# First attention tiles woven into the last groups of the sublayer before, a new order of the queues ahead of the loop, and one division per tile

## The edit

Queues of all five engines get a new order ahead of the attention's loop. `project_qk(0)` and `project_qk(1)` go up in PE's queue, and tile 0's sixteen banks of scores, with their maxima on DVE, stand between the last groups' work instead of behind it; the PSUM banks that the first tiles use are changed for that. The early queues are changed too: the sums of absolute weights, the weights' rounding, the convolution and the second half's normalisation change places. The context is read by PE from `X`, where it already lies, instead of from two copies that DMAs made for each tile. In the loop, the two divisions per tile become one: eight matmuls with 36 picked columns each, in place of eight with 128, one reciprocal, and one product. The values are copied by one ACT instruction in place of two.

```diff
-        def rotary_pair(j):
-            return 1 if j < 3 else turned_pair(j - 3, 8)
+        def rotary_bank(j):
+            return (0, 4, 4)[j] if j < 3 else 2 + 2 * turned_pair(j - 3, 8)
...
 # SP: order of issues; both kinds of context copies are gone
-            context(0, 0)
-            value_context(0)
-            context(0, 1)
-            context(0, 2)
-            for c in range(2):
-                for b in range(2):
-                    keys(0, c, b)
-                    queries(0, c, b)
+            for b in range(2):
+                keys(0, 0, b)
+                queries(0, 0, b)
+            keys(0, 1, 0)
+            queries(0, 1, 0)
             maxima(0, 0, 0)
+            keys(0, 1, 1)
+            queries(0, 1, 1)
...
 # ACT: the beginning
             absum(0)
+            absum(1)
             round_w(0)
-            absum(1)
             tokens(0)
+            absum(2)
+            round_w(1)
             first_taps(0)
-            absum(2)
             convolved(0, (0,))
-            round_w(1)
             absum(3)
...
 # ACT: the last groups
-            scan_inputs(2)
+            decays(2)
+            scan_copies(2)
+            rounded_z(1)
+            rotary(0)
             exp_dt(3, 0)
             exp_dt(3, 1)
-            rounded_z(1)
...
             tanh_c(3)
             rounded_z(2)
-            rotary(0)
             integers_z(2)
+            rotary(1)
             silu(3)
...
             rounded_z(3)
             integers_z(3)
+            rotary(2)
...
-            rotary(1)
             maxima(0, 0, 0)
-            rotary(2)
...
 # DVE: the new beginning
+            scale_w(0)
+            largest_token(0)
+            norm(1)
+            scale_w(1)
+            round_tokens(0)
+            ternary(0)
+            dve.wait_ge(consts, 4)
+            scaled_input(0)
+            centre_tokens(1)
+            scale_w(2)
+            convolve(0)
+            limits()
+            largest_x(0)
+            ternary(1)
+            largest_token(1)
+            ternary(2)
+            round_tokens(1)
...
 # DVE: the new end of the first sublayer
+            scans(3)
+            maxima(0, 0, 0)
+            gates(3)
+            dve.wait_ge(n_st, 3)
+            dve.wait_ge(x1n_ok, 2)
+            moments(2)
+            maxima(0, 0, 1)
+            maxima(0, 1, 0)
+            largest_z(3)
+            add_output(2)
+            normalise(2)
+            maxima(0, 1, 1)
+            maxima(0, 2, 0)
+            add_output(3)
+            maxima(0, 2, 1)
+            maxima(0, 3, 0)
+            maxima(0, 3, 1)
...
+            def divide(j):
+                dve.wait_ge(nm_full, j + 1)
+                w = ps[:, 7, 0:8 * GRP * (HD + 1)].rearrange("p (n r) -> p n r", r=HD + 1)
+                dve.reciprocal(rec[:], w[:, :, HD]).then_inc(nm_rec, 1)
...
+                dve.tensor_tensor(att.rearrange("p q (n d) -> p (q n) d", d=HD), w[:, :, 0:HD],
+                                  rec[:].rearrange("p (n a) -> p n a", a=1).to_broadcast([P, 32, HD]),
                                   ALU.mult).then_inc(nm_read, 1)
...
 # PE
-                        for k, src in enumerate((x1n, ctxt[slot])):
+                        for k, src in enumerate((x1n, X[:, j])):
...
-            def divide(j, b):
-                take(nm_read, 2 * j + b + 1)
-                pe.wait_ge(o_read, 2 * j + b + 1)
-                for q in range(2):
-                    for hg in range(HG):
-                        n = 2 * q + hg
-                        last = pe.transpose(ps[:, 7, n * P:(n + 1) * P], oS[b][:, hg * D + q * P:hg * D + (q + 1) * P],
-                                            identf[:])
+            def divide(j):
+                take(nm_read, j + 1)
+                pe.wait_ge(o_read, 2 * j + 2)
+                pick = identf[:].rearrange("p (g r) -> p g r", g=GRP)[:, :, 0:HD + 1]
+                for o in range(2):
+                    for q in range(2):
+                        for b in range(2):
+                            n = (4 * q + 2 * b + o) * GRP * (HD + 1)
+                            last = pe.matmul(ps[:, 7, n:n + GRP * (HD + 1)], oS[o][:, b * D + q * P:b * D + (q + 1) * P],
+                                             pick, start=True, stop=True)
                 last.then_inc(nm_full, 1)
...
+            project_b(3, 0)
+            pe.wait_ge(in_att, 64)
+            project_qk(0)
+            project_b(3, 1)
+            project_c(2, 0)
+            back_z(1)
...
+            project_c(3, 1)
+            project_qk(1)
             pe.wait_ge(zq_ok, GT * (NG - 2))
             pe.wait_ge(kone, 32)
...
+            scores(0, 0, 0, 0)
+            back_z(2)
+            tokens_h(3, 0)
+            tokens_h(3, 1)
+            scores(0, 0, 0, 1)
+            scores(0, 0, 1, 0)
+            project_out(2)
+            scores(0, 0, 1, 1)
+            back_z(3)
+            scores(0, 0, 2, 0)
+            project_out(3)
+            project_qk(2)
+            scores(0, 0, 2, 1)
+            maxima(0, 0, 0)
+            scores(0, 0, 3, 0)
+            scores(0, 0, 3, 1)
```

More of the change, by code:

```diff
@@ L162, in decoder @@
                                                                               spare(al, 1)]
-        vst = [dtt[:, 2 * i:2 * i + 2].rearrange("p b (k h d) -> p b k h d", k=2, h=HEADS) for i in range(2)]
+        vst = [dtt[:, 2 * i:2 * i + 2].rearrange("p k (b h d) -> p k b h d", b=2, h=HEADS) for i in range(2)]
         tqk = taps[:, 0:2].rearrange("p n a t -> p n (a t)").rearrange("p n (r t) -> p n r t", r=2)
         rot = [taps[:, 2, 2 * i:2 * i + 2].rearrange("p a t -> p (a t)") for i in range(2)]
-        ctxt = [taps[:, 3, 2 * i:2 * i + 2].rearrange("p a t -> p (a t)") for i in range(2)]
-        ctxv = xmw[:, 3]
         x1n = xmw[:, 2]
@@ L357, in maxima @@
                     m_in[slot][b], 16)
[L359 to L372, removed]
-            context(0, 0)
-            value_context(0)
-            context(0, 1)
-            context(0, 2)
-            for c in range(2):
-                for b in range(2):
-                    keys(0, c, b)
-                    queries(0, c, b)
+            for b in range(2):
[3 more added lines that the diff above has]
+            queries(0, 1, 0)
             maxima(0, 0, 0)
+            keys(0, 1, 1)
+            queries(0, 1, 1)
             def step(i, c, last=9):
-                if last > 3:
-                    context(i, c + 3)
                 maxima(i, c, 1)
-                if last > 1:
-                    value_context(2 * i + c + 1)
                 if last > 2:
@@ L496, in _ @@
             pool.wait_ge(in_att, 64)
[L497 to L509, removed]
+            for j in range(NT):
                 rotate(1, j)
@@ L515, in _ @@
                 split(0, j)
+                if j == 1:
+                    pool.wait_ge(z_ok, CT * HALVES)
+                    for i in range(2):
+                        for k in range(2):
+                            pool.memset(vst[i][:, k, :, :, HD + 1:32], 0.0).then_inc(vpad, 1)
+                            pool.memset(vst[i][:, k, :, :, HD:HD + 1], 1.0).then_inc(vpad, 1)
             pool.wait_ge(in_f[0], 16)
@@ L687, in _ @@
             act.wait_ge(na_ok, 1)
-            scan_inputs(0)
+            decays(0)
+            first_taps(1)
             rounded_x(1, 0)
             rounded_x(1, 1)
-            first_taps(1)
             integers_x(1)
+            scan_copies(0)
+            convolved(1, (0,))
+            convolved(1, (1,))
             exp_dt(1, 0)
             exp_dt(1, 1)
-            convolved(1, (0,))
             ln_dt(1, 0)
@@ L703, in _ @@
             rounded_x(2, 1)
-            integers_x(2)
             silu(0)
             act.preload_act_table_set("natural_log_exp_and_others")
+            integers_x(2)
             rounded_z(0)
-            scan_inputs(1)
-            integers_z(0)
+            decays(1)
+            scan_copies(1)
             exp_dt(2, 0)
             exp_dt(2, 1)
-            residual(1)
             ln_dt(2, 0)
@@ L716, in _ @@
             tanh_c(1)
+            integers_z(0)
             rounded_x(3, 0)
             rounded_x(3, 1)
+            residual(1)
             integers_x(3)
@@ L721, in _ @@
             act.preload_act_table_set("natural_log_exp_and_others")
-            scan_inputs(2)
+            decays(2)
+            scan_copies(2)
+            rounded_z(1)
+            rotary(0)
             exp_dt(3, 0)
             exp_dt(3, 1)
-            rounded_z(1)
             ln_dt(3, 0)
             ln_dt(3, 1)
+            act.preload_act_table(ACT.Exp)
+            tanh_c(2)
+            integers_z(1)
+            decays(3)
             act.preload_act_table_set("silu_and_others")
-            integers_z(1)
-            tanh_c(2)
             silu(2)
-            act.preload_act_table_set("natural_log_exp_and_others")
-            scan_inputs(3)
-            act.preload_act_table_set("silu_and_others")
+            scan_copies(3)
```

(215 more changed lines are left out.)

169 lines of the change are left out of this document (14 added, 155 removed).

## What the kernel has to compute

```python
x = x + _L0_attn_ref(_layernorm(x), ...)            # gated scan, ternary weights
x = x + _L0_xattn_ref(_layernorm(x), ctx_2048, ...) # cross attention, 8 heads of 8 channels
x = x + _L0_ffn_ref(_layernorm(x), ...)             # gated feed-forward in fp8

# the first: bitlinear rounds weights to -1, 0, 1 and each token's channels to 8 bits
xc = depthwise_conv1d(bitlinear(rmsnorm(x), input_proj_w), conv_w, conv_b)
dt = clip(softplus(bitlinear(xc, dt_proj_w)), 0.001, 1.0)
b_t, c_t = split(clip(bitlinear(xc, x_proj_w), -5, 5))
prefix = cumprod(exp(clip(dt * A, -10, 0)))         # over a sequence
y = prefix * cumsum(dt * b_t / prefix_shift) * tanh(c_t)
out = bitlinear(silu(y), out_proj_w)

# the second: sequences are the "channels" (64 = 8 heads x 8), the 256 features the "positions"
q, k, v = Wq @ x + bq, Wk @ c + bk, Wv @ c + bv
q, k = rope(q), rope(k)                             # rotary turn of half of each head
p = softmax(q . k / sqrt(8))
out = Wo @ (p . v) + bo
```

## Where the time went without the edit

| | before |
|---|---|
| time, median of 3 runs | 298.02 us (296.79 to 299.91) |
| the profiled execution, time / span | 297.73 us / 295.9 us |
| busy: PE, DVE, ACT, POOL | 228.9, 232.0, 197.7, 103.6 us |
| DVE reduction of one score bank (L1159), 128 of them | 686 ns mean, 82.2 us in all |
| granted PE clock, 50 to 75 us / 125 to 150 us / 175 to 250 us | 1.00 / 0.57 / 1.00 |

### Its profile

One profiled execution on the slowest core, in us unless ns is written; L12 is line 12 of the kernel. 1 busy time (PEld: TensorE's weight loads), 2 busy tenths in 40 slices (PEclk: granted clock), 3 DMA queues, 4 the chain that ended last, 5 costly groups with the idle time before them and its releaser, 6 DMA issues. The chain is left out here.

```text
span 295.9 us, 5848 instructions
## 1 busy us (share of the span) xinstructions
PE 228.9 (77%) x2090; PEld 122.8 (41%) x2090; DVE 232.0 (78%) x470; ACT 197.7 (67%) x291; POOL 103.6 (35%) x150
## 2 busy tenths in 40 slices
PE   0197467896576856648939999999999989978994
PEld 0153234543345434334222344444444343337993
DVE  4949986988798999985747698989898889445653
ACT  2549035459898997844117698888888878873562
POOL 6972991000050001274644080817263920020000
PEclk9997959999997999775555799999999999999999
DMA  7950000029004100001110111111111110000111
GB/s 224 400 184 1 0 0 2 1 70 355 0 3 144 54 0 20 0 4 47 27 50 20 38 59 39 54 46 54 44 53 44 45 37 21 3 0 2 35 55 53
DMA packets 14899, 16.96 MB, mean 57 GB/s; under 512 B 2569, under 2 KB 12953, under 8 KB 14873
## 3 DMA queue, kind: packets, MB, share of 16 engines
q1 hardware_dynamic: 14872, 16.62, 17.3%
HBM read 10.17 MB, written 1.05 MB: 38 GB/s over the span
## 5 line engine op out<-in xcount | busy, mean ns | idle before, releaser
L1159 DVE TENSOR_REDUCE mx<-ps 128x2 f16<-128x512 f32 x128 | 82.2, 686 | 13.4 <-PE ps L1584 11.5
L1584 PE MATMUL ps<-xpp 32*128 32x256 f16 x256 | 43.3, 302 | 4.5 <-DVE mx L1159 3.2
L768 ACT ACTIVATE xc<-ps 128x1024 f32<-128x1024 f32 x32 | 32.6, 1019 | 11.7 <-PE ps L1615 11.6
L479 POOL TENSOR_TENSOR taps<-taps,ropet 128x512 f32<-128x512 f32 x16 | 21.0, 1315 | 52.9 <-ACT taps L659 52.9
L1615 PE MATMUL ps<-xpp 32*128 32x256 f16 x256 | 27.2, 288 | 4.7 <-DMA xpp<-xpp 4.6
L1338 PE MATMUL ps<-W,xq 128*128 128x512 bf16 x96 | 23.9, 392 | 4.4 <-DVE dtt L977 2.8
L1632 PE MATMUL ps<-xc,dtt 128*32 128x256 f32 x256 | 22.2, 421 | 1.0 <-ACT cc L774 0.6
L1584 PEld LDWEIGHTS ps<-xpp 32*128 32x128 f16 x256 | 12.4, 95 | 19.3 <-DVE mx L1159 16.8
L768 ACT ACTIVATE pp<-ps 128x1024 f32<-128x1024 f32 x16 | 16.3, 1025 | 4.4 <-PE ps L1615 4.4
L768 ACT ACTIVATE al<-ps 128x1024 f32<-128x1024 f32 x16 | 16.2, 1014 | 3.0 <-PE ps L1615 2.8
L1270 DVE TENSOR_TENSOR uu<-ps,uu 128x1024 fp8e4<-128x1024 f32 x8 | 9.8, 1224 | 9.3 <-ACT uu L835 6.6
(11 more groups left out here) (173 smaller groups left out, 568.5 us busy)
## 6 DMA issues: line engine op xcount, KB each, us to landing
xpp<-xpp SPq DMA_DIRECT2D x96, 32.0 KB, 1.9
W<-w_x SPq DMA_DIRECT2D x1, 2048.0 KB, 12.3
W<-w_gate SPq DMA_DIRECT2D x1, 2048.0 KB, 7.6
X<-x_in SPq DMA_DIRECT2D x2, 512.0 KB, 4.5
W<-w_dt SPq DMA_DIRECT2D x1, 1024.0 KB, 7.7
W<-w_lin SPq DMA_DIRECT2D x1, 1024.0 KB, 10.1
X<-ctx_in SPq DMA_DIRECT2D x1, 1024.0 KB, 5.5
taps<-X SPq DMA_DIRECT2D x8, 128.0 KB, 2.0
```

Of the source, the lines that this page charges most:

```text
L479: pool.tensor_tensor(tqk[:, n], tqk[:, n], ropet[:], ALU.mult).then_inc(qk_add[n], 1)
L768: act.activation(pt[2 * u + q], ps[:, p:p + 2, :], ACT.Exp).then_inc(e_ok, 1)
L1159: dve.tensor_reduce(mx[b][:, hg, :, 2 * pair + e], ps[:, e, :].rearrange("p (q k) -> p q k", q=2), AX, ALU.max, negate=True).then_inc(s_re ...
L1584: yield pe.matmul(ps[:, g % 2, q * D:(q + 1) * D], qst[slot][head, b, hg, q * P:(q + 1) * P], kst[slot][head, b, hg, :], start=True, stop= ...
```

## Timing with the edit

Change in run time: +3.6%.

The changed kernel takes 310.07 us (median of 4 runs, 306.06 to 312.79) where the kernel before took 297.85 us beside it (4 runs, 296.79 to 299.91): it is some 12 us slower. The longest run, 312.79 us, counts as a slow one, and over the means of the others the ratio is 1.0357 with an interval of 1.0238 to 1.0476. It is also the profiled execution, with a span of 311.0 us, so the trace shows the loss about 2.7 us too large.

What follows compares the result with a forecast made beforehand. Engines waiting for one another bound the start, no full engine the passage to attention, PE the loop; 4 + 7.5 + 4 = 15.5 us off 298 gives 282.5, predicted as 283 us, 8 times in 10 between 275 and 292.

Steps and rivals of the forecast that it cites:

- the start's order: Ahead of the first group's maxima: of ACT's 5.99 us standing still some 4 go, and the sublayer hands them on.
- the weaving and the passage: Passage to attention, 125 to 150 us: reductions between the last groups shorten DVE's waits of 3.98 and 3.90 us; 7.5 us.
- the division in the loop: PE, per tile: 36 columns for 128 save 0.6 of 1.3 us, weight loads staying; 4 us over seven tiles.
- The way to the other side: Woven queues block at tile 0's scores: 6 us lost there, 4 at the start, 4 won in the loop; 304 us.
- the context's copies were not waited for: In the loop: nothing waited for the context's DMA copies, so dropping them counts for nothing.

## Looking back

### Why the prediction was wrong

**The outcome and its main cause.** The kernel became 12 us slower (310.07 us for 297.85) because of the new division in the loop. With the two divisions of before put back, and all else as changed, it took 299.13 us, so the division costs 10.9 us; with the new division alone put into the kernel before, that took 309.52 us beside 298.01, 11.5 us more. Forecast were 283 us, between 275 and 292, from three gains of 4, 7.5 and 4 us. By medians of runs with parts put back, the three are:

| part | forecast | measured | how |
|---|---|---|---|
| the start's order | -4 | +4.8 | 299.13 - 294.30, old division in both |
| the weaving and the passage | -7.5 | -3.7 | 294.30 - 298.01 |
| the division in the loop | -4 | +10.9 | 310.07 - 299.13 |

**The division: wrong in sign.** The step that failed was to price an f32 matmul by its columns: "with 36 columns for 128 I take 0.6 of the 1.3 us as saved". The kernel's transposes of f32 tiles run as one instruction each, 273 ns, with a load of 140 ns. The matmuls with the picked columns run as two each, of about 280 ns, with two loads of 192 ns. Eight of them are sixteen on PE, and take 1.98 us where the two divisions took 1.32, and PE is the fullest engine of the loop. Nothing was gained by fewer columns, since at 36 and at 128 columns one instruction lasts the same, and the next starts about 0.11 us after it either way. The trace of before showed the doubling, in rows that the prediction did not read. The values are weighed with f32 matmuls, four at a time in the source, and a row of them there has eight:

```profile
189.29 0.64 PE L1632 MATMUL ps<-xc,dtt 128*32 128x256 f32 x8
```

The Trainium skill states, on the page "TensorE: Matmul & The Clock Gate", section "Terms", that matmuls and weight loads have a transpose mode that is four times faster for f32. No row here names the mode; the direction agrees, and the size here is two instructions for one, not four.

**What joining added.** With 36 columns, but still two divisions a tile, the kernel took 304.15 us beside 298.19. Its tile is 14.82 us for 13.98, and from the first tile's last division to the last tile's it is 96.6 us for 91.1, which is 5.5 of its 6.0 us. Joined into one block, in a kernel that is otherwise the one before, the loss is 5.4 us more. By the traces 3.5 us of it lie between the first block and the last (100.1 us for 96.6), and 2.5 us behind the start of the last (33.0 us to the end for 30.5), of which some 1.0 us is the block itself (1.95 us for the last half's 0.98); the first block starts 0.5 us earlier. In the stretches of that kernel where most of it went, the granted clock had fallen: over 4 us each it was 0.60, 0.76 and 0.64, where before it was 1.00. In the changed kernel it stood at 0.50, the lower of the two levels of 1.2 and 2.4 GHz, from 268 to 276 us. PE had been busy for nearly all of those stretches, and had just run the block of sixteen. Not every fall is like that: the changed kernel's clock was also down around 249 us, 10 us behind a block, and 17 of the 24 blocks in the three traces with a joined block have no fall right behind them. That the falls come with the joined block is shown, since all three of those traces have them, and in none of the five with two divisions a tile did the clock leave 1.00 in the loop, from 172 to 264 us. By what property of the block it falls was not separated and stays open: its length, or its place, since joining also moves the division of a tile's first four heads from its own step into the next. The cost varies with it: with the joined block and POOL's memsets moved, the shortest of four runs took 302.02 us at a mean granted clock of 0.924, the longest 311.32 us at 0.873.

**The start: wrong in sign, and little was there to hand on.** The forecast was that taking the first group's convolution and maxima forward ends some 4 of ACT's 5.99 us of waiting. But the new order also moves the second half's norm ahead of the tokens' rounding on DVE. There a 128 x 4 operation met POOL's memsets, and took 4.28 us until the third memset ended, where it takes 0.35 us without them. In the kernel before the same memsets fell into a wait of DVE's own, as its timeline shows:

```profile
18.68 1.45 DVE L931 TENSOR_TENSOR xpp<-ps,scb 128x512 f32<-128x512 f32 x2 [3.23 <-PE ps L1412]
...
16.07 1.84 POOL L441 MEMSET al<- 128x2080 f32 x1
17.84 1.83 POOL L442 MEMSET uu<- 128x2080 f32 x1
```

With the memsets moved to the front of POOL's queue (and the old division) the kernel took 294.96 us instead of 299.13, which is 4.2 of the 4.8 us that the order had lost. Even so the forecast 4 us were not there: freed of the memsets, ACT still waited 5.22 us for the first group's largest values (5.98 us with the old order), and its result came 0.85 us earlier (37.94 for 38.79 us). These 0.85 us were not handed on either: the last scan ended at 130.75 us for 130.32, and the kernels took 294.96 and 294.30 us, alike within the spread of their runs. The Trainium skill, page "SBUF — State Buffer", section "SBUF: two separate sides", says that a VectorE operation in a mode that takes two ports shares a pair of ports with GpSimd by an exclusive lock, which is held for a whole instruction. No row here names the mode; the trace agrees that one waits for the other, 4.28 us for 0.35, but here it waited through three memsets, not one. With the memsets moved, an operation of the same line waited for the end of one alone (0.29 us), so why it was three remains open.

**The passage: right in mechanism and size, but not what the kernel gained.** 7 to 8 us were forecast, and with the old division and the old start the passage from the last scan to the first step's maxima shortened by 7.7 us (21.4 us for 29.1), with both of DVE's long waits gone. The kernel gained 3.7 us (294.30 us for 298.01). The step that failed was to count what the reductions fill and not what tile 0's new work takes from the groups it stands among: the last scan ended 4.5 us later, through scans that ran beside POOL's products (1.9 us), DVE's wait for a projection out that now stands behind the last group's transposes in PE's queue and ran at the lower clock (2.0 us), and about 0.5 us ahead of both.

**The way to the other side.** The forecast named one, in which the woven queues block, at 304 us. The direction was right by luck, and the mechanism was not what made it slower: the weaving did hold the last groups up, by 4.5 us, but won more than that, and the loop, counted there as a gain of 4 us, lost 10.9. The chances of 0.90 for faster and 0.04 for slower had no room for an error in the division, which was the only term that is multiplied by the tiles.

**Not tried.** That the context's copies were not waited for was not separated from the weaving, nor was the single copy of the values. One joined block of the old transposes was not run either; it would tell the joining from the kind of matmul.

### What to carry to other kernels

Before an f32 transpose on PE is replaced by an f32 matmul with fewer columns, count the instructions that the trace shows for each one in the source, for both kinds, and their loads: here eight became sixteen, and 36 columns for 128 saved nothing. In a loop bound by PE, price such a term first, since it is multiplied by the tiles (0.84 us a tile here, by the kind of instruction alone), and let its error, not that of the queues' order, set the range. When DVE work is moved, look at what POOL does at its new time: a four-number operation beside memsets cost as much as the whole reorder was to bring, and moving four lines of POOL's queue gave 4.2 us back.

### What the runs showed of the hardware

- A DVE operation on 128 x 4 numbers took 4.28 us beside three POOL memsets in a row (1.83, 1.82 and 0.52 us) and 0.35 us without them; it was held from the first to the end of the third. With the memsets moved, an operation of the same line took 0.29 us and ended 0.04 us behind the memset that it met, with the next one already running. Beside a POOL product of 128 x 512 numbers two DVE operations were longer as well, but less: 1.50 us for 0.42, and 1.65 for 1.24, while POOL's own took 1.72 us (1.27 at the median).
- An f32 matmul of 36 columns was recorded as two instructions of 279 ns, with two loads of 192 ns; an f32 transpose of 128 columns as one of 273 ns, with a load of 140 ns. Either kind starts about 0.11 us after the one before it.
- In the loop the granted clock fell to 0.60 over 4 us, and in places to 0.50, though PE was busy for 3.88 to 4.00 of 4 us: in all three traces with the joined block of sixteen, mostly right behind one, and in none of the five with two divisions a tile.
